# Expert gates as broadcast rows from device memory, and the down product split by its waits

## The diff under test

The gates of chunk 0 are still broadcast by the `select` matmul. Those of chunks 1 to 5 are transposed to rows (16 x 384), copied to SBUF by ScalarE, stored to a tensor in device memory, and read back by 80 DMAs of the SyncE queue, one for each expert and chunk, each spreading one row of 384 gates over 128 partitions into one of 8 ring slots. VectorE multiplies silu by the gate first, and the up product after that; the up product's bank is therefore waited for through `hg_sb`. The down product's two matmuls with `hg_hi` wait for `hg_hi` alone, and its third for `hg_lo`. The last chunk works on 336 columns and not on 384. The routing steps and the transposes of gates in chunk 0 are reordered.

```diff
+LAST_CHUNK = T0 + TXT_TOKENS - (CHUNKS - 1) * CHUNK
...
+GATE_STEPS = {9: 1, 10: 3, 14: 2, 15: 4, 16: 5}
+GATE_ORDER = list(GATE_STEPS.values())
+RING = 8
...
+def columns(c):
+
+    return LAST_CHUNK if isinstance(c, int) and c == ROUNDS - 1 else CHUNK
...
+            def send_gate(n, e):
+
+                sp.wait_ge(hg_sb, n * (E + 1) + (e - RING + 2) if e >= RING else (n - 1) * (E + 1) + (e + RING + 2))
+                cols = slice((n - 1) * CHUNK, n * CHUNK) if isinstance(n, int) else bass.ds(n * CHUNK - CHUNK, CHUNK)
+                sp.dma_start(gate_ring[e % RING], gate_dram[e:e + 1, cols].broadcast_to([P, CHUNK])
+                             ).then_inc(s_ring[e % RING], 16)
...
+            def keep_gates(n):
+
+                s = slice((n - 1) * CHUNK, n * CHUNK)
+                act.wait_ge(gT_sb, GATE_ORDER.index(n) + 2)
+                act.dma_start(gate_dram[:, s], gate_rows[:, s]).then_inc(s_grow_first if n == 1 else s_grow, 16)
...
                     if r >= 2:
-                        pe.wait_ge(su_sb, c * ROUND + (r - 1))
-                    split_product(ps[:, 2 + r % 2, 0:CHUNK], 1, e, h_hi[:, tok], h_lo[:, tok]).then_inc(up_psum, 1)
+                        pe.wait_ge(hg_sb, c * ROUND + (r - 1))
+                    split_product(ps[:, 2 + r % 2, 0:n], 1, e, h_hi[:, tok], h_lo[:, tok]).then_inc(up_psum, 1)
...
-                    if e < E:
+                    if first and 1 <= r <= E:
                         if r >= 2:
                             pe.wait_ge(hg_sb, c * ROUND + (r - 1))
-                        nc.tensor.matmul(ps[:, 4 + r % 2, 0:CHUNK], select[:, e, :], gateT[:, tok],
+                        nc.tensor.matmul(ps[:, 4 + r % 2, 0:n], select[:, e, :], gateT[:, tok],
                                          start=True, stop=True).then_inc(gb_psum, 1)
...
-                    pe.wait_ge(hglo_sb, c * ROUND + (j + 1))
+                    pe.wait_ge(hghi_sb, c * ROUND + (j + 1))
...
-                    split_product(ps[:, 6 + kj % 2, 0:CHUNK], 2, ej, hg_hi[:, j % 2, :], hg_lo[:, j % 2, :],
-                                  start=(ej == E), stop=(ej == E - 1)).then_inc(d_psum, 1)
+                    down, wl, wh = ps[:, 6 + kj % 2, 0:n], w_lo[:, ej, 2 * D:3 * D], w_hi[:, ej, 2 * D:3 * D]
+                    nc.tensor.matmul(down, wl, hg_hi[:, j % 2, 0:n], start=(ej == E), stop=False)
+                    nc.tensor.matmul(down, wh, hg_hi[:, j % 2, 0:n], start=False, stop=False)
+                    pe.wait_ge(hglo_sb, c * ROUND + (j + 1))
+                    nc.tensor.matmul(down, wh, hg_lo[:, j % 2, 0:n], start=False, stop=(ej == E - 1)
+                                     ).then_inc(d_psum, 1)
...
+                    if not shared:
+                        q = r // (E + 1) * E + r % (E + 1) - 1 - E
+                        if q < 0:
+                            dve.wait_ge(gb_psum, r)
+                            gate = ps[:, 4 + r % 2, 0:CHUNK]
+                        else:
+                            dve.wait_ge(s_ring[q % RING], c * (16 * (2 * E // RING)) + 16 * (q // RING + 1))
+                            gate = gate_ring[q % RING]
+                        factor = su_t
+                        nc.vector.tensor_tensor(su_t[:, r % 2, 0:n], silu_t[:, r % 2, 0:n], gate[:, 0:n], ALU.mult
+                                                ).then_inc(su_sb, 1)
+                        dve.wait_ge(su_sb, c * ROUND + (r + 1))
+                    dve.wait_ge(up_psum, c * ROUND + (r + 1))
+                    if r >= 2:
                         dve.wait_ge(hglo_sb, c * ROUND + (r - 1))
-                    nc.vector.tensor_tensor((hg_t if shared else su_t)[:, r % 2, :], silu_t[:, r % 2, :],
-                                            ps[:, 2 + r % 2, 0:CHUNK], ALU.mult).then_inc(su_sb, 1)
+                    last = nc.vector.tensor_tensor(hg_t[:, r % 2, 0:n], factor[:, r % 2, 0:n],
+                                                   ps[:, 2 + r % 2, 0:n], ALU.mult)
+                    last.then_inc(su_sb if shared else hg_sb, 1)
```

More of the change, by code:

```diff
@@ L80 @@
 LATE_BANKS = {3: 3, 4: 4, 5: 5}
-ROUTE_STEPS = {**{r: [(1, r - 1)] for r in range(1, 9)}, 9: [(2, 0)], 10: [(2, 1)], 11: [(2, 2), (2, 3)], 12: [(2, 4)],
-               13: [(2, 5), (2, 6)], 14: [(2, 7)]}
-GATE_STEPS = {10: 1, 12: 2, 15: 3, 16: 4, 17: 5}
+ROUTE_STEPS = {**{r: [(1, r - 1)] for r in range(1, 8)}, 8: [(2, 0)], 9: [(2, 1)], 10: [(2, 2), (2, 3)], 11: [(2, 4)],
+               12: [(2, 5), (2, 6)]}
+GATE_STEPS = {9: 1, 10: 3, 14: 2, 15: 4, 16: 5}
+GATE_ORDER = list(GATE_STEPS.values())
+RING = 8
 TXT_SPARE = {7: (8, 2, 2), 8: (10, 2, 2)}
@@ L291, in build @@
         place = sb("place", [P, TILES, 8], U32)
+        gate_rows = v_all[:].rearrange("p b d -> p (b d)")[0:E, 0:(CHUNKS - 1) * CHUNK]
+        gate_dram = nc.dram_tensor("gate_rows", (E, (CHUNKS - 1) * CHUNK), F32, kind="Internal").ap()
+        after_probs = probsT[:].rearrange("p a b k -> p (a b k)")
+        in_ctx = COLS // CHUNK
+        gate_ring = [ctxT[:, k * CHUNK:(k + 1) * CHUNK] if k < in_ctx else
+                     after_probs[:, (k - in_ctx) * CHUNK:(k - in_ctx + 1) * CHUNK] for k in range(RING)]
         slots = qT[:].rearrange("p (k s t) -> p k s t", k=3, s=2)
@@ L361, in build @@
         hglo_sb = sem("hglo_sb")
+        s_grow, s_grow_first = sem("s_grow"), sem("s_grow_first")
+        s_ring = [sem(f"s_ring{k}") for k in range(RING)]
         s_wqkv, s_wo, s_w1, s_w2 = sem("s_wqkv"), sem("s_wo"), sem("s_w1"), sem("s_w2")
@@ L777, in _, with store_chunk @@
                              ).then_inc(s_expert[e % STAGE], 16)
[L778 to L781, removed]
+            def send_gate(n, e):
[3 more added lines that the diff above has]
+                             ).then_inc(s_ring[e % RING], 16)
+            def store_chunk(n):
+                sp.wait_ge(final_sb, n + 2)
+                sp.dma_start(out[n * CHUNK:(n + 1) * CHUNK, :].rearrange("(t p) d -> p t d", p=P),
+                             x_tok[:, n * CHUNK_TILES:(n + 1) * CHUNK_TILES, :]).then_inc(s_out, 16)
+            for n in range(1, CHUNKS):
+                if n == 1:
+                    sp.wait_ge(s_grow_first, 16)
+                if n == 2:
+                    sp.wait_ge(s_grow, 16 * (CHUNKS - 2))
+                for e in range(E):
+                    send_gate(n, e)
+                    if e == 12:
+                        store_chunk(n - 1)
+            store_chunk(CHUNKS - 1)
             sp.wait_ge(s_out, 16 * CHUNKS)
@@ L880, in _ @@
                     pool.wait_ge(scores_psum, LAYERS * N_TXT + JOINT_UNITS.index(("tail", 1)) + 1)
-                    nc.gpsimd.memset(gateT[:].bitcast(F32), 0.0).then_inc(s_zero, 1)
+                    nc.gpsimd.memset(gateT[:, 0:CHUNK].bitcast(F32), 0.0).then_inc(s_zero, 1)
                 if b == 13:
@@ L911, in low_part @@
                         pool.wait_ge(d_psum, c * ROUND + (r - 1))
-                    nc.gpsimd.tensor_tensor(hg_lo[:, r % 2, :], hg_t[:, r % 2, :], hg_hi[:, r % 2, :].bitcast(F32),
+                    n = columns(c)
+                    nc.gpsimd.tensor_tensor(hg_lo[:, r % 2, 0:n], hg_t[:, r % 2, 0:n], hg_hi[:, r % 2, 0:n].bitcast(F32),
                                             ALU.subtract).then_inc(hglo_sb, 1)
@@ L1080, in _, with take_first_gates, take_gates @@
             nc.scalar.activation(table_carrier[:], eps_t[0:1, 0:1], ACT.Silu)
[L1081 to L1084, removed]
+            def take_first_gates():
+                act.wait_ge(gT_psum, 1)
+                nc.scalar.activation(gateT[0:2 * E, 0:CHUNK], ps[0:2 * E, GATE_BANK, 0:CHUNK], ACT.Copy
+                                     ).then_inc(gT_sb, 1)
+            def take_gates(n):
+                act.wait_ge(gT_psum, GATE_ORDER.index(n) + 2)
+                nc.scalar.activation(gate_rows[:, (n - 1) * CHUNK:n * CHUNK], ps[0:E, GATE_BANK, 0:CHUNK], ACT.Copy
+                                     ).then_inc(gT_sb, 1)
+            def keep_gates(n):
+                s = slice((n - 1) * CHUNK, n * CHUNK)
+                act.wait_ge(gT_sb, GATE_ORDER.index(n) + 2)
+                act.dma_start(gate_dram[:, s], gate_rows[:, s]).then_inc(s_grow_first if n == 1 else s_grow, 16)
             def expert_act(c, r):
+                n = columns(c)
                 if taken(c, r):
@@ L1090, in expert_act @@
                         act.wait_ge(su_sb, c * ROUND + (r - 1))
-                    nc.scalar.activation(silu_t[:, r % 2, :], ps[:, r % 2, 0:CHUNK], ACT.Silu).then_inc(silu_sb, 1)
+                    nc.scalar.activation(silu_t[:, r % 2, 0:n], ps[:, r % 2, 0:n], ACT.Silu).then_inc(silu_sb, 1)
                     if isinstance(c, int) and c == 0 and r == 1:
-                        take_gates(0)
+                        take_first_gates()
                 if r >= 1 and taken(c, r - 1):
@@ L1098, in expert_act @@
                         act.wait_ge(d_psum, c * ROUND + (j - 1))
```

(52 more changed lines are left out.)

## What the kernel has to compute

```python
def _swiglu(combined):
    gate, up = jnp.split(combined, 2, axis=-1)
    return jax.nn.silu(gate) * up
...
shared_out = _swiglu(xf @ shared_gate_up.T) @ shared_down.T
logits = xf @ gate_w.T
affinity = jax.nn.sigmoid(logits)
routing_scores = affinity + expert_bias
_, sel = jax.lax.top_k(routing_scores, TOP_K)
sel_aff = jnp.take_along_axis(affinity, sel, axis=1)
gating = sel_aff / (sel_aff.sum(axis=-1, keepdims=True) + 1e-09)
combined = jnp.einsum('td,efd->tef', xf, expert_gate_up)
hidden = _swiglu(combined)
expert_out = jnp.einsum('tef,edf->ted', hidden, expert_down)
sel_out = jnp.take_along_axis(expert_out, sel[:, :, None], axis=1)
routed_out = jnp.einsum('tk,tkd->td', gating, sel_out)
out = shared_out + routed_out
```

## The kernel as it stood

| what | value |
|---|---|
| time, median of 3 | 623.11 us |
| the profiled execution's own time | 624.58 us |
| its span in the profile | 622.6 us |
| TensorE busy | 549.7 us (88%) |
| VectorE / ScalarE / GpSimd busy | 418.8 / 281.1 / 325.8 us |
| DMA | 13.10 MB, mean 21 GB/s |

### One profiled run, no edit

How to read it: one execution, slowest core, us unless ns; L and a number is a source line. 1 busy time by engine, 2 the same in 40 slices (tenths; PEclk the granted TensorE clock), 3 DMA queues, 4 the chain that set the end, 5 groups by cost and what they waited for, 6 DMA issues and landing times.

```text
span 622.6 us, 13974 instructions
## 1 busy us (share of the span) xinstructions
PE 549.7 (88%) x4892; PEld 447.0 (72%) x4892; DVE 418.8 (67%) x1143; ACT 281.1 (45%) x545; POOL 325.8 (52%) x350
## 2 busy tenths in 40 slices
PE   0469999998989999999969899867989999999996
PEld 0247767775867667776724676656979999999995
DVE  2766767686767776786672488875976666666663
ACT  3215454445334363445222566634455555555543
POOL 6738145831577054932530559753545555555553
PEclk9979999999999999999979899966999999999999
DMA  8200001000100001000100012100000000000000
GB/s 260 73 2 15 2 6 48 13 0 4 44 4 12 0 5 45 0 0 0 51 1 1 1 40 78 52 1 0 2 1 15 1 14 1 13 0 13 0 14 13
DMA packets 12036, 13.10 MB, mean 21 GB/s; under 512 B 2417, under 2 KB 10049, under 8 KB 11874
## 3 DMA queue, kind: packets, MB, share of 16 engines
q1 hardware_dynamic: 10242, 10.64, 5.7%
q10 hardware_dynamic: 1440, 1.40, 0.8%
q0 software_dynamic: 320, 0.63, 0.3%
HBM read 11.48 MB, written 1.18 MB: 20 GB/s over the span
## 4 chain that ended last, share of the span: by engine, by line
PE 68%; DVE 10%; POOL 9%; issue 8%; ACT 4%; DMA 0%; POOLq 0%; DVEq 0%; SPq 0%; ACTq 0%
PE ps L1347 8%; PE ps L1349 8%; PE ps L1348 8%; PE ps L475 6%; PE ps L1244 6%; PE ps L519 4%; PE ps L1211 3%; PE ps L502 3%; PE ps L1375 2%; PE ps L493 2%; POOL k_exp L659 2%; PE ps L723 2%; POOL x_tok L814 2%; POOL x_tok L792 2%; PE ps L710 2%
## 5 line engine op out<-in xcount | busy, mean ns | idle before, releaser
L912 POOL TENSOR_TENSOR hg_lo<-qT,hg_hi 128x384 fp32r<-128x384 f32 x102 | 103.7, 1016 | 81.9 <-ACT hg_hi L1099 81.0
L659 POOL TENSOR_TENSOR k_exp<-kT,const 128x512 f32<-128x512 f32 x80 | 83.3, 1067 | 60.8 <-PE ps L481 21.0
L1768 DVE TENSOR_TENSOR qT<-qT,ps 128x384 f32<-128x384 f32 x102 | 56.5, 554 | 55.1 <-ACT qT L1091 30.9
L1091 ACT ACTIVATE qT<-ps 128x384 f32<-128x384 f32 x102 | 50.1, 492 | 82.4 <-PE ps L1349 82.4
L1347 PE MATMUL ps<-h_hi,w_lo 128*128 (+1 forms) x204 | 70.6, 346 | 0.0
L1349 PE MATMUL ps<-h_lo,w_hi 128*128 (+1 forms) x204 | 69.5, 341 | 0.0
L1348 PE MATMUL ps<-h_hi,w_hi 128*128 (+1 forms) x204 | 69.3, 340 | 0.0
L702 POOL TENSOR_TENSOR veps<-mv,eps_t 128x3 f32<-128x3 f32 (+2 forms) x36 | 7.6, 210 | 108.4 <-DVE mv L688 108.3
L591 ACT ACTIVATE probsT<-ps 128x512 f32<-128x512 f32 (+2 forms) x58 | 37.4, 645 | 55.7 <-PE ps L502 47.0
L629 DVE TENSOR_REDUCE neg_max<-ps 128x8 f32<-128x512 f32 (+2 forms) x58 | 40.8, 704 | 29.3 <-PE ps L481 21.5
L1778 DVE TENSOR_TENSOR qT<-qT,ps 128x384 f32<-128x384 f32 x96 | 53.3, 555 | 10.3 <-PE ps L1375 1.2
(11 more groups left out here) (198 smaller groups left out, 1247.4 us busy)
## 6 DMA issues: line engine op xcount, KB each, us to landing
w_stage<-in_w_exp SPq DMA_DIRECT2D x17, 192.0 KB, 2.4
w_t<-in_w SPq DMA_DIRECT2D x8, 256.0 KB, 2.6
out_tokens<-x_tok SPq DMA_DIRECT2D x6, 192.0 KB, 2.1
patches<-in_patches SPq DMA_DIRECT2D x1, 1024.0 KB, 9.4
w_qkv_t<-in_w_qkv SPq DMA_DIRECT2D x4, 192.0 KB, 2.3
row<-in_row SPq DMA_DIRECT2D x4, 192.0 KB, 3.3
x_norm<-in_pos SPq DMA_DIRECT2D x1, 576.0 KB, 9.6
masks<-in_masks SPq DMA_DIRECT2D x1, 348.5 KB, 6.2
```

The costliest lines, as they stand in the source:

```text
L659: nc.gpsimd.tensor_tensor(kview(b), kT[:, col:col + MAIN].unsqueeze(1).broadcast_to([P, NH, MAIN]), head_mask.unsqueeze(2).broadcast_to([P ...
L912: nc.gpsimd.tensor_tensor(hg_lo[:, r % 2, :], hg_t[:, r % 2, :], hg_hi[:, r % 2, :].bitcast(F32), ALU.subtract).then_inc(hglo_sb, 1)
L1091: nc.scalar.activation(silu_t[:, r % 2, :], ps[:, r % 2, 0:CHUNK], ACT.Silu).then_inc(silu_sb, 1)
L1768: nc.vector.tensor_tensor((hg_t if shared else su_t)[:, r % 2, :], silu_t[:, r % 2, :], ps[:, 2 + r % 2, 0:CHUNK], ALU.mult).then_inc(su_s ...
```

## Measured

The edit saved 2.9% of the run time.

The kernel after takes 604.98 us, the median of 4 runs (603.29 to 606.26), against 623.04 us for the kernel before (4 runs): a ratio of 0.9705 (95% interval 0.9674 to 0.9736), 18.1 us less.

A forecast was written before the change was run, and what follows sets the result against it. The prediction took the experts to be bound by TensorE, which showed no idle time. Its terms summed as 623.1 - 13.9 + 2 - 1 = about 610 us, with a range of 606.5 to 615.

The forecast's parts named there:

- one matmul fewer in 80 steps: Expert steps: ten matmuls become nine, 80 x 0.174 = 13.9 us saved while TensorE stays the limit; step 1.74 to 1.57 us.
- The split wait: Expert steps: the 4.64 us chain just fits 4.53 us, as the first two down matmuls no longer await the low part.
- the chain would not fit at the ends of chunks: Chunk ends: VectorE and ScalarE have an extra operation each, so the chain does not fit; 2 us allowed as a cost.
- the last chunk's 336 columns: Last chunk: 3.3 us saved if columns set the pace, but the chain hardly shortens, so 1 us counted.
- The rival of the prediction: Expert steps: chain grows to 5.0 us under new traffic and sets a 1.80 us step; about 628 us; chance of slower 0.04.

## Looking back

### Why the prediction was wrong, and where it was right

**The main cause: one matmul fewer in 80 steps on a full TensorE, which pays because the low part is waited for later.** The prediction took 80 x 0.174 = 13.9 us for the gate matmul. With a matmul of the same form put back and its product unread, the kernel took 617.88 us and not 604.98: 12.9 us, and its steps were back at 1.75 us. In the 64 steps of chunks 1 to 4 the matmul is worth 11.0 us, 0.172 each, and 1.8 us more in the last chunk, where it has 336 columns. This part was right.

**The split wait carries it, as forecast.** The prediction said that the chain of an expert (silu, two multiplications, high part, low part) would just fit the shorter step, because two of the three down matmuls no longer wait for the low part. In the trace after, the low part ends 0.11 us after the first of them starts and 0.24 us before the third. With all three waiting for it the kernel took 615.83 us, 10.9 more than with the split; the split alone on the kernel before gave 0.3% (0.1 to 0.4), 0.45 us of it in the expert stage of its trace, where with ten matmuls the low part ended some 0.27 us ahead of the first down matmul. So the two halves of the change are worth little apart: without the split most of the matmul's gain turns into a wait of TensorE for GpSimd, and with ten matmuls the split has almost nothing to shorten. The kernel after with neither half was not run.

**The step that failed first: that the chain would not fit at the ends of chunks, where VectorE and ScalarE have an extra operation each, "and I allow 2 us for that".** It cost at most some tenths of a us. The allowance came from a chain read as just as long as its time limit: 4.64 us from the gate product to the end of the low part, against 4.53 to the third down matmul, with some 0.1 of the chain put down to a wait behind the next silu (0.25 by the timeline). That chain belongs to an expert at the end of a chunk. The next one, in a steady step of the kernel before, takes 537.25 + 1.02 - 533.79 = 4.48 us:

```profile
533.79 0.34 PE L1347 MATMUL ps<-h_hi,w_lo 128*128 x1
...
537.25 1.02 POOL L912 TENSOR_TENSOR hg_lo<-qT,hg_hi 128x384 fp32r<-128x384 f32 x1 [0.65 <-ACT hg_hi L1099]
```

And the chain holds one step in itself, because the high part stands behind the silu of the next expert: 4.47 us at a step of 1.75, 4.29 at 1.57, so 2.72 us and one step. So in the kernel after 0.24 us were to spare in a steady step. At the ends of chunks the chain grows to 4.6 to 4.8 us, but three transposes on TensorE put the down matmuls off as well, and in chunks 1 to 4 the low part always ended at least 0.18 us before the third down matmul. The two steps around a chunk's end took 2.00 + 1.83 us before, 0.33 more than two steady steps of 1.75; after, 1.81 + 1.66 us, 0.33 more than two of 1.57. Four chunks of 17 steps took 108.70 us in all, and 68 x 1.57 + 4 x 0.33 = 108.1; most of the 0.6 us between them lies in chunk 3, where TensorE stands 0.4 us in one place without a wait that the profile shows (0.2 us before the change).

**The second: the last chunk's 336 columns were put at 1 us, because "the chain hardly shortens".** With 384 columns back, the last chunk took 2.2 us more in the trace. The matmuls follow one another in 0.155 us at 336 columns and in 0.174 at 384, and the step fell to 1.39 us; the chain did not hold it there, since silu fell from 0.49 to 0.45 us, the multiplications from 0.55 to 0.50 and the low part from 1.02 to 0.91. The Trainium skill, "TensorE: Matmul & The Clock Gate", section "Back-to-back issue gap", has the isolated gap of two matmuls grow by one cycle of 2.4 GHz for each column; for 48 columns that is 20 ns, and the traces show 19.5. The sustained figures that the section gives for streams like this one, with a weight load for each matmul, grow more slowly with the columns; the traces do not bear them out here. The full rate for 17 steps, 3.3 us, would have been wrong too: three of the 17 run at 384.

With these two terms as they were measured, 0 and 2.2, the sum is 623.1 - 13.9 - 2.2 = 607.0 us, in the range of the prediction. **What it had no term for** makes up the rest. The clearing of the gate buffer by GpSimd, in the attention stage ahead of the experts, fell from 2.01 to 0.41 us, and the lead of the kernel after grew by 0.63 us over that stage. The first step of chunk 1 took 2.37 us before and 1.65 after, 0.7 us less: before, three transposes of gates stood in it, and TensorE waited 0.29 us for ScalarE's copy of gates ahead of them; after, the reordered transposes all stand in chunk 0.

From the last expert's gate product to the end it is 8.68 us and not 9.55. The traces tell the parts of that. Up to the last down matmul it is 3.74 us and not 4.66; with all three down matmuls waiting for the low part it is 4.14 and with 384 columns 4.08, so the split gives 0.40 us of it here and the columns 0.34. The store of the last tokens starts 0.04 us after VectorE's last addition has ended, and 0.39 us after it before:

```profile
619.21 0.55 DVE L1788 TENSOR_TENSOR x_tok<-x_tok,ps 128x384 f32<-128x384 f32 x1 [3.64 <-PE ps L1397]
620.15 0.38 SPq L780 DMA_DIRECT2D out_tokens<-x_tok  x1
```

```profile
599.39 0.55 DVE L1860 TENSOR_TENSOR x_tok<-x_tok,ps 128x384 f32<-128x384 f32 x1 [3.48 <-PE ps L1456]
599.98 0.39 SPq L807 DMA_DIRECT2D out_tokens<-x_tok  x1
```

These 0.35 us separate the two kernels whose stores stand in a loop of SyncE (before, and before with the split alone) from the four whose stores are written out one by one; the loop was not tried alone. Against this, the last three transposes of the kernel after took 0.90 us at a mean granted clock of 0.55, so mostly at the lower of its two levels (1.2 GHz), where the kernel before had 0.55 us at 1.00.

Together these are 0.63 + 0.7 + 0.87 = 2.2 us, which ends at 604.8.

**The rival of the prediction**, that the chain would grow under the new DMA traffic and make the kernel slower at 628 us, did not happen: the low part takes 1.02 us as before, and no compute engine waits for a gate row.

Not tried: the up product first and the gate second on VectorE, with the gates still from the ring. Whether the order of the two multiplications matters with nine matmuls is open. With ten it did not: the chain of a steady step is 4.47 us in the kernel before and in the kernel after with the tenth matmul put back.

### What to carry to other kernels

On a full engine an instruction taken out was worth its issue distance and not its listed duration (0.172 us each here, at a distance of 0.174, where the row says 0.34), but only if the dependence chain fits the shorter period as well. So work out both from one expert in the timeline: when each operand is ready, and when the first instruction that waits for it starts. Take that expert from a steady step, and ask which part of its chain is itself a wait of one step: that part shrinks with the step. Where one accumulation reads an early and a late operand, put the wait for the late one in front of the matmul that reads it; here the operand came 0.11 us after the first of three matmuls had started and 0.24 us before the one that needed it, and that was worth 10.9 us.

### What had not been expected of the hardware

Two matmuls of 48 columns less follow one another 19.5 ns sooner (1.39 / 9 = 0.1545 against 0.174 us), though the weight load between them is listed with 187 to 188 ns in both cases: the listed load was no floor for the distance. 80 broadcasts of 192 KB within 140 us, at 116 to 133 GB/s in the full stretches, left the durations of the engines as they were, within 1% (the mean low part 1.016 us before and 1.023 after). And with all three down matmuls waiting for the low part, a chain a little too long for its period, steps settled into a pattern of two, 1.83 and 1.57 us in turn; one step in the timeline would then mislead by 8%, and the mean of a chunk does not.
